# Routed experts and a quantised FFN on one core: the order of the start rewritten, the last tile transposed on TensorE

## The chip, the cores and the metric

One core of one Trainium2 chip runs one program. The metric is the device time of the run in microseconds, the median over several executions.

## What is computed

Input x has 4 x 512 = 2048 rows (tokens) of 512. Each token belongs to one of E = 4 experts by its id; an expert uses one 512 x 512 matrix three times (gate, up, down). A BitNet FFN with 2048 hidden columns follows.

```python
def xattn(hidden, token_ids, W):            # W = ctx, (4, 512, 512)
    expert_ids = minimum(clip(token_ids, 0, 24999) // 6250, 3)
    for e in range(4):
        g = silu(hidden @ W[e].T)
        y = (g * (hidden @ W[e].T)) @ W[e].T
        out = where(expert_ids == e, y, out)

def ffn(x, w_gate, w_up, w_down, ln_weight):
    # bit_linear: x rounded to 127 levels by its row maximum, w to -1, 0, 1 by its mean
    h = silu(bit_linear(x, w_gate)) * bit_linear(x, w_up)
    h = ln_weight * h * rsqrt(mean(h * h) + 1e-6)
    return bit_linear(h, w_down)

x = x + xattn(layernorm(x), token_ids, ctx)
x = x + ffn(layernorm(x), w_gate, w_up, w_down, ln_weight)
```

## The kernel before

The order of each engine is written out by hand, and semaphores join the engines. Each engine is a queue: what waits at its head holds all behind it.

**Start.** VectorE (DVE) sorts the 2048 tokens by expert. GpSimd (POOL) gathers the sorted rows with indirect DMAs, one per slot of 128 rows: NS = 19 slots, three extra ones for tiles that two experts share (`gather(s)`, L455). The expert matrices come in by SyncE's queue (SP), and TensorE (PE) transposes them in 16 groups of four 128x128 fp32 transposes (`transpose_group(g)`, L809) into PSUM banks of the table `CT_BANK`. ScalarE (ACT) writes each group as fp16 (`group_hi`, L629) and DVE writes what the rounding left (`group_lo`, L1172). Both need a scale from the largest norm: `norms` on ACT, `norms_diagonal(g)` on DVE, one fp32 product on PE (`spread_norms`), then `scales(g)` on DVE (L1057), a chain of ten tiny instructions whose first result for others is the column C_SC and whose last three are the columns Z, H and Y. `scales(0)` serves the first three experts, `scales(1)` the fourth. `keep_warm(n)` issues n products that nobody reads.

**Slots.** For each slot s: `slot_stats` (DVE, three instructions), `slot_r` (POOL: a power and a product), `slot_xn` (ACT: the normalised rows), `slot_xt` (PE: four transposes), `slot_xh` (ACT) and `slot_xl` (DVE: high and low part), `slot_z` (PE: 12 products), `slot_silu` (ACT), `slot_h` (DVE), `slot_ht`, `slot_hh`, `slot_hl`, `slot_y` (12 products), `slot_add` (DVE). From slot 3 on the scales are read per slot from three tables that POOL makes in nine instructions when all six columns of both scales stand (`slot_tables`, L472). Beside the slots ACT sums the FFN weights (`weight_abs`) and POOL makes them ternary.

**FFN.** 16 tiles of 128 rows, u = 0 to 15. In step u PE does the gate and up products of tile u, in four parts, between them the down product (`down`, L993, 16 products in four parts) of tiles u-3 and u-2. For a tile, DVE makes h (`hidden`, L1371), POOL multiplies by ln_weight (`weigh`, L524), ACT sums squares (`square`), DVE takes the maximum over two halves (`hidden_max`), POOL makes the root (`h_scalars`: p_v, p_r) and later two scale factors (`h_steps`: p_a, p_d; p_d waits for the result of the tile two before, whose factor it overwrites), DVE the factor v_f (`hidden_factor`), ACT rounds to int16 (`tile_qi`, L738), DVE converts to bf16 (`hidden_q`, L1409), SP transposes by DMA (`tile_qT`, L393), PE multiplies, DVE adds the row (`result`, L1417) into one of two buffers, and POOL scatters it (`scatter`, L553). `result` waits until the buffer's scatter of two tiles before has landed. In the last tile the rounding and the DMA transpose go in two halves, and PE runs KEEP_WARM = 14 unread products at L1018 ahead of `down` of that tile.

Of the kernel before, what the change touches and what calls it, by code (L numbers as in the profile page):

```python
# [22 lines left out]
ROOT_SCALE = QMAX / QUANT_EPS  # L23


def routed_experts_then_quantised_ffn(
# [34 lines left out]
    with ctx:  # L61
# [20 lines left out]
        half_neg = sb("half_neg", [P, 1], F32)  # L82
        warm = sb("warm", [P, 1], F32)
# [110 lines left out]
        CT_BANK = [4, 5, 2, 3, 6, 7, 2, 3, 6, 7, 6, 7, 6, 7, 2, 1]  # L194
# [87 lines left out]
        qT_first = sem("qT_first")  # L282
# [59 lines left out]
        KEEP_WARM = 14  # L342
# [15 lines left out]
        def halves(u):  # L358


            if u == NT - 1:
                return [(i, slice(i * F // 2, (i + 1) * F // 2), slice(i * FK // 2, (i + 1) * FK // 2)) for i in range(2)]
            return [(0, slice(0, F), slice(0, FK))]
# [9 lines left out]
        def _(sp):  # L373
# [19 lines left out]
            def tile_qT(u, par):  # L393
# [7 lines left out]
                for i, cols, chunks in halves(u):  # L401
                    if i:
                        sp.wait_ge(q_ok, u + 1 + i)
                    first_half = len(halves(u)) == 2 and i == 0
                    sp.dma_start_transpose(out=qT[par][:, chunks, :], in_=qh[:, cols]).then_inc(
                        qT_first if first_half else qT_ok[par], 16)
# [15 lines left out]
            def step(u, par):  # L422
                if live(u + 1):
                    tile_qxT(u + 1, 1 - par)
                if live(u - 1):
                    tile_qT(u - 1, 1 - par)
# [11 lines left out]
        def _(pool):  # L438
            nc.gpsimd.memset(half_neg[:, :], -0.5).then_inc(consts, 1)
            nc.gpsimd.iota(tpos_i, [[1, CPP]], base=0, channel_multiplier=CPP).then_inc(consts, 1)  # L440
# [141 lines left out]
            def step(u, par):  # L582
# [15 lines left out]
                if live(u - 3):  # L598
# [7 lines left out]
        def _(act):  # L606
# [131 lines left out]
            def tile_qi(u, par):  # L738
# [4 lines left out]
                for _, cols, _ in halves(u):  # L743
                    nc.scalar.activation(qi[:, cols], hw[par][:, cols], ACT.Copy, scale=sh[:, par, 12:13]).then_inc(qi_ok, 1)  # L744
# [32 lines left out]
            def step(u, par):  # L777
# [9 lines left out]
                if live(u - 1):  # L787
# [748 lines left out]
```

## Time and profile before

| | us |
|---|---|
| median of 3 runs | 334.93 (334.66 to 337.38) |
| the profiled execution | 335.37 |
| its span | 333.6 |
| TensorE busy in the span | 304.5 (91%) |
| VectorE, GpSimd, ScalarE busy | 243.4, 231.5, 215.8 |

The span runs from the first to the last instruction; 1.8 us of the profiled time lie around it. Times in rows are us from its start. A bracket at a row's end is the idle time of that engine just before, and who ended it; "issue" is a wait that nothing in the profile explains. The modelled end of a matmul overlaps the next start, so pitches are taken from start to start. "x4" joins four instructions in one row.

### The profile page before, as it was taken

The numbers are of one execution on the slowest core, as the hardware profiler recorded it, in microseconds if no ns is written. First come the engines' busy times: TensorE is split into PE (matmuls) and PEld (weight loads), VectorE is DVE, ScalarE is ACT, GpSimd is POOL, SyncE is SP. The second block draws the span as 40 slices with busy tenths as digits, with TensorE's granted clock in tenths as the row PEclk, the third lists the DMA queues.
The fourth block names the chain that finished last, engine by engine and source line by source line (L and its number), as shares of the span: only waits on it lengthen the run. The fifth ranks groups of instructions, "written<-read, shape, count | busy, mean of one in ns | idle before, by whom it ended". The sixth has DMA issues, their size and how long they took to land. (4 is left out here: it accounts for less than half of the span.)

```text
span 333.6 us, 5619 instructions
## 1 busy us (share of the span) xinstructions
PE 304.5 (91%) x1501; PEld 151.1 (45%) x1502; DVE 243.4 (73%) x559; ACT 215.8 (65%) x303; POOL 231.5 (69%) x297
## 2 busy tenths in 40 slices
PE   1779989999999999969789999999999999999962
PEld 1526645555455555534334444444444444444421
DVE  5787875766874666735887988988989889877630
ACT  3566759767666745414679777788677786776520
POOL 2356655137677678923787799899799997899731
PEclk9989999999999999999999999999999999999999
DMA  6899599006999397740034324444235443354360
GB/s 214 324 305 391 192 310 372 8 0 96 278 211 236 64 119 199 123 83 18 16 64 79 75 67 99 107 90 88 73 88 111 95 81 80 81 110 94 75 149 31
DMA packets 77712, 44.16 MB, mean 132 GB/s; under 512 B 68145, under 2 KB 68145, under 8 KB 77553
## 3 DMA queue, kind: packets, MB, share of 16 engines
q1 hardware_dynamic: 74880, 34.62, 44.1%
q0 software_dynamic: 2800, 9.18, 7.9%
q8 instruction: 14, 0.23, 0.3%
q14 instruction: 18, 0.14, 0.1%
HBM read 22.81 MB, written 4.19 MB: 81 GB/s over the span
## 5 line engine op out<-in xcount | busy, mean ns | idle before, releaser
L989 PE MATMUL psum<-WT,STAGE 128*128 128x512 bf16 x512 | 120.0, 379 | 4.5 <-DMA STAGE<-STAGE 2.6
L529 POOL TENSOR_TENSOR STAGE<-STAGE 128x512 f32<-128x512 f32 x64 | 81.4, 1272 | 24.3 <-DVE STAGE L1379 23.9
L989 PEld LDWEIGHTS psum<-WT,STAGE 128*128 128x128 bf16 x512 | 49.9, 98 | 65.4 <-DVE STAGE L1379 2.9
L1004 PE MATMUL psum<-WT,CT 128*128 128x512 bf16 x256 | 64.6, 379 | 4.2 <-DMA CT<-STAGE 4.2
L1379 DVE SCALAR_TENSOR_TENSOR STAGE<-psum,sx,STAGE 128x512 f32<-128x512 f32 x64 | 47.9, 748 | 17.6 <-PE psum L989 8.5
L724 ACT ACTIVATE STAGE<-psum,sx 128x512 f32<-128x512 f32 x64 | 43.2, 676 | 17.7 <-PE psum L989 17.6
L897 PE MATMUL psum<-CT,xT 128*128 x228 | 53.6, 386 | 0.1
L897 PE MATMUL psum<-CT,hT 128*128 x228 | 52.3, 379 | 0.9 <-issue 0.9
L744 ACT ACTIVATE STAGE<-STAGE,sh 128x2048 int16<-128x2048 f32 (+1 forms) x17 | 32.2, 1901 | 28.3 <-DVE sh L1407 28.3
L1004 PEld LDWEIGHTS psum<-WT,CT 128*128 128x128 bf16 x256 | 24.8, 98 | 35.2 <-DMA CT<-STAGE 5.7
L1386 DVE TENSOR_REDUCE sh<-STAGE 128x1 f32<-128x1024 f32 x32 | 38.6, 1206 | 0.3 <-POOL STAGE L529 0.3
L735 ACT ACTIVATE CT<-STAGE 128x1024 bf16<-128x1024 f32 x32 | 33.7, 1053 | 2.7 <-DVE STAGE L1379 2.4
L465 POOL TENSOR_TENSOR rx<-ve,half_neg 128x1 f32<-128x1 f32 x19 | 10.6, 555 | 35.4 <-DVE ve L1191 35.3
L897 PEld LDWEIGHTS psum<-CT,xT 128*128 128x128 f16 x228 | 22.6, 99 | 24.7 <-issue 2.9
L897 PEld LDWEIGHTS psum<-CT,hT 128*128 128x128 f16 x228 | 22.3, 98 | 24.6 <-issue 1.6
L1226 DVE SCALAR_TENSOR_TENSOR h_a<-psum,h_scale,g_a 128x512 f32<-128x512 f32 x16 | 12.0, 751 | 27.6 <-ACT g_a L627 26.4
L572 POOL TENSOR_SCALAR STAGE<-STAGE,wscale 128x2048 int32<-128x2048 f32 x12 | 23.7, 1976 | 1.2 <-DVE wscale L1452 1.2
L558 POOL DMA_INDIRECT out_dram<-CT,idx x16 | 17.0, 1064 | 10.6 <-DVE CT L1423 8.1
L578 POOL TENSOR_SCALAR w_tern<-STAGE 128x2048 bf16<-128x2048 int32 x12 | 22.7, 1893 | 1.0
L751 ACT ACTIVATE w_junk<-STAGE 128x2048 bf16<-128x2048 f32 x12 | 22.9, 1908 | 0.0
L660 ACT ACTIVATE hT<-psum 128x512 f16<-128x512 f32 x19 | 11.3, 596 | 16.0 <-PE psum L890 15.8
L1415 DVE CAST STAGE<-STAGE 128x2048 bf16<-128x2048 int16 (+1 forms) x17 | 11.5, 678 | 12.9 <-ACT STAGE L744 12.9
(157 smaller groups left out, 406.0 us busy)
## 6 DMA issues: line engine op xcount, KB each, us to landing
STAGE<-experts_dram SPq DMA_DIRECT2D x4, 1024.0 KB, 9.6
STAGE<-w_gate_dram SPq DMA_DIRECT2D x8, 512.0 KB, 8.9
STAGE<-w_up_dram SPq DMA_DIRECT2D x8, 512.0 KB, 8.0
STAGE<-w_down_dram SPq DMA_DIRECT2D x8, 512.0 KB, 5.0
STAGE<-ln_weight_dram SPq DMA_DIRECT2D x1, 1024.0 KB, 5.4
CT<-STAGE SPq DMA_TRANSPOSE x17, 4.3
X<-x_dram,idx POOLq DMA_INDIRECT x16, 6.5
STAGE<-STAGE SPq DMA_TRANSPOSE x16, 2.4
```

The costliest lines, as they stand in the source:

```text
L529: nc.gpsimd.tensor_tensor(hw[par][:, c * D:(c + 1) * D], h[:, c * D:(c + 1) * D], lnw[:, c * D:(c + 1) * D], ALU.mult).then_inc(hw_ok, 1)
L572: nc.gpsimd.tensor_scalar(w_chunk(c).bitcast(I32), w_chunk(c), col(wscale, c // WN), 0.0, ALU.mult, ALU.add).then_inc(w_int, 1)
L578: nc.gpsimd.tensor_scalar(w_tern[c % 2][:, :], w_chunk(c).bitcast(I32), 1.0, -1.0, ALU.min, ALU.max).then_inc(w_q, 1)
L724: nc.scalar.activation(g_b[n % RING], gate_ps[pair(n)], ACT.Silu, scale=sx[:, par, 6:7]).then_inc(gs_ok, 1)
L735: nc.scalar.activation(junk, h[:, half * F // 2:(half + 1) * F // 2], ACT.Square, scale=float(F) ** -0.5 / ROOT_SCALE, accum_out=sh[:, par ...
L744: nc.scalar.activation(qi[:, cols], hw[par][:, cols], ACT.Copy, scale=sh[:, par, 12:13]).then_inc(qi_ok, 1)
L751: nc.scalar.activation(w_junk[:, :], w_chunk(c), ACT.Abs, accum_out=col(wsum, c)).then_inc(w_abs, 1)
L897: last = nc.tensor.matmul(ps, rows[:, part * KC + k, :], CT[:, bass.ds(off + (cpart * KC + k) * D, D)], start=(part == 0 and cpart == 0 an ...
L989: last = nc.tensor.matmul(ps[pair(n)].rearrange("p (c i) -> p c i", i=P), qxT[par][:, k, :], block_w[:, k, :, :], start=(k == 0), stop=(k ...
L1004: last = nc.tensor.matmul(d_ps[par].rearrange("p (c i) -> p c i", i=P), qT[par][:, k, :], rows_w[:, k, :, :], start=(k == 0), stop=(k == F ...
L1379: nc.vector.scalar_tensor_tensor(h[:, c * D:(c + 1) * D], up_ps[pair(n)], sx[:, par, 7:8], g_b[n % RING], ALU.mult, ALU.mult).then_inc(hb_ ...
L1386: nc.vector.tensor_reduce(sh[:, par, 5 + half:6 + half], hw[par][:, half * F // 2:(half + 1) * F // 2], AXX, ALU.max, apply_absolute_value ...
```

## The change

Start: `norms_diagonal(0)` stands ahead of small sums on DVE. The Z, H and Y columns leave `scales` for a new `scale_columns(g)`: for 0 behind two `group_lo`, for 1 behind `slot_xl(3)`; the first mask and two sums come later. `slot_stats(4)` goes ahead of `scales(1)`, `slot_r(4)` ahead of the tables and of two gathers, `slot_xn(4)` ahead of `slot_hh(2)`. Transpose group 6 goes into bank 1 and right behind the first scale product, group 7 behind `slot_xt(0)`, group 8 ahead of `slot_ht(0)`. `keep_warm` is 9, 6 and 10 where it was 6, 12 and 2.

Last tile: DVE takes the maximum in finer pieces, rounds all four 512-column blocks in fp32 by adding 1.5 x 2^23 (`hidden_q_last`), PE transposes the 16 blocks of 128 in fp32, and ACT and DVE take two banks each to bf16 and subtract the constant again (`last_out`). The int16 and bf16 copies, both DMA transposes and the 14 unread products go. The scatter of tile 12 moves behind `h_steps(15)`. A variable is renamed from `last` to `done_by`; those lines are left out here.

```diff
-        CT_BANK = [4, 5, 2, 3, 6, 7, 2, 3, 6, 7, 6, 7, 6, 7, 2, 1]
+        CT_BANK = [4, 5, 2, 3, 6, 7, 1, 2, 6, 7, 6, 7, 6, 7, 2, 1]
...
-        KEEP_WARM = 14
+        LAST_PS = [bank[b] for b in (5, 7, 2, 3)]
...
@@ gpsimd
-            for s in range(12, 15):
-                gather(s)
+            gather(12)
+            slot_r(4)
+            gather(13)
+            gather(14)
             slot_tables()
-            slot_r(4)
             slot_r(5)
...
                     h_steps(u - 1, 1 - par)
+                if live(u - 1) and last(u - 1):
+                    scatter(u - 4, par)
...
-                if live(u - 3):
+                if live(u - 3) and not last(u):
                     scatter(u - 3, 1 - par)
@@ scalar
             group_hi(5)
+            group_hi(6)
             slot_silu(0)
-            group_hi(6)
             slot_xh(1)
             group_hi(7)
             slot_hh(0)
+            group_hi(8)
             slot_xn(2)
-            group_hi(8)
...
+            slot_xn(4)
             slot_hh(2)
-            slot_xn(4)
...
+            def last_out(c):
+                act.wait_ge(round_ok, 1)
+                act.wait_ge(last_t, c + 1)
+                act.wait_ge(d_ok, NT - 2)
+                nc.scalar.activation(qT[(NT - 1) % 2][:, c * KC:(c + 1) * KC, :], LAST_PS[c].rearrange("p (k t) -> p k t", k=KC),
+                                     ACT.Identity, bias=round_neg[:, :]).then_inc(last_act, 1)
...
+            last_out(0)
+            last_out(2)
@@ tensor
-            keep_warm(6)
+            keep_warm(9)
+            spread_norms(0)
+            keep_warm(6)
+            transpose_group(6)
+            keep_warm(10)
-            spread_norms(0)
-            keep_warm(12)
...
             slot_xt(0)
-            keep_warm(2)
+            transpose_group(7)
             pe.wait_ge(off_ok, NX + 1)
             slot_z(0)
-            transpose_group(6)
-            transpose_group(7)
             slot_xt(1)
+            transpose_group(8)
             slot_ht(0)
-            transpose_group(8)
             transpose_group(9)
...
+            def last_transposes(c):
+                pe.wait_ge(last_q, c + 1)
+                pe.wait_ge(hb_ok, NC * NT)
+                for k in range(KC):
+                    a = (c * KC + k) * P
+                    done_by = nc.tensor.transpose(LAST_PS[c][:, k * P:(k + 1) * P], h[:, a:a + P], ident)
+                done_by.then_inc(last_t, 1)
...
-                    for _ in range(KEEP_WARM):
-                        last = nc.tensor.matmul(y_ps[0], qT[1 - par][:, 0, :], WT[:, down0:down0 + D], start=True, stop=True)
-                    last.then_inc(kept_warm, 1)
+                    for c in range(NC):
+                        last_transposes(c)
@@ vector
+            def scale_columns(g):
+                sc = SCALES[g]
                 nc.vector.tensor_scalar(col(sc, Z_SC), col(sc, RR), 2.0**-14 / XN_SCALE, None, ALU.mult).then_inc(scale_cols, 1)
...
             group_lo(0)
             group_lo(1)
+            scale_columns(0)
+            group_lo(2)
             slot_stats(1)
-            group_lo(2)
             group_lo(3)
             slot_xl(0)
             group_lo(4)
             group_lo(5)
+            group_lo(6)
             slot_stats(2)
             slot_h(0)
-            group_lo(6)
...
             slot_add(0)
+            slot_stats(4)
             scales(1)
             slot_h(2)
...
             slot_xl(3)
+            scale_columns(1)
             slot_hl(2)
-            slot_stats(4)
             slot_stats(5)
...
+            def hidden_q_last(u, par):
+                dve.wait_ge(v_f, u + 1)
+                dve.wait_ge(sq_ok, 2 * (u + 1))
+                for c in range(NC):
+                    cols = slice(c * D, (c + 1) * D)
+                    nc.vector.tensor_scalar(h[:, cols], hw[par][:, cols], sh[:, par, 12:13], ROUND,
+                                            ALU.mult, ALU.add).then_inc(last_q, 1)
...
+            def last_out(c):
+                dve.wait_ge(last_t, c + 1)
+                dve.wait_ge(d_ok, NT - 2)
+                nc.vector.tensor_scalar(qT[(NT - 1) % 2][:, c * KC:(c + 1) * KC, :],
+                                        LAST_PS[c].rearrange("p (k t) -> p k t", k=KC),
+                                        -ROUND, None, ALU.add).then_inc(last_dve, 1)
```

GpSimd, around the tables (L480 to L484), before. L465 and L468 are `slot_r`, the DMA rows are gathers.

```order
L456 DMA X1<-x_dram,idx 128x512 x3
L480 TENSOR_SCALAR WT<-is_b,scales1 128x19 [waits off_ok,scale_cols]
...
L484 TENSOR_TENSOR y_scale<-y_scale,WT 128x19 [waits of_a_ok,of_b_ok]
L465 TENSOR_TENSOR rx<-ve,half_neg 128x1 [waits xn_ok,ln_ve]
L468 TENSOR_SCALAR nmr<-mv,rx 128x1 [waits ln_r]
L465 TENSOR_TENSOR rx<-ve,half_neg 128x1 [waits xn_ok,ln_ve]
L468 TENSOR_SCALAR nmr<-mv,rx 128x1 [waits ln_r]
L456 DMA X1<-x_dram,idx 128x512 x4
```

The `slot_r` of slots 4 and 5 both stand behind the tables, four gathers behind them. The same place in the changed kernel:

```order
L456 DMA X1<-x_dram,idx 128x512
L465 TENSOR_TENSOR rx<-ve,half_neg 128x1 [waits xn_ok,ln_ve]
L468 TENSOR_SCALAR nmr<-mv,rx 128x1 [waits ln_r]
L456 DMA X1<-x_dram,idx 128x512 x2
L480 TENSOR_SCALAR WT<-is_b,scales1 128x19 [waits off_ok,scale_cols]
...
L484 TENSOR_TENSOR y_scale<-y_scale,WT 128x19 [waits of_a_ok,of_b_ok]
L465 TENSOR_TENSOR rx<-ve,half_neg 128x1 [waits xn_ok,ln_ve]
L468 TENSOR_SCALAR nmr<-mv,rx 128x1 [waits ln_r]
L456 DMA X1<-x_dram,idx 128x512 x4
```

One `slot_r`, that of slot 4, stands ahead of the tables; that of slot 5 and four gathers still stand behind them, and the next `slot_r` (6) behind those.

VectorE in the changed kernel, from the added `slot_stats(4)` (L1216 to L1224) through `scales(1)` (L1091 to L1109) to the three columns (L1114 to L1117).

```order
L1216 BN_STATS st<-X1 128x6 [waits ln_mv,x_in4]
L1220 BN_AGGR mv<-st 128x2 [waits xn_ok,ln_bn]
L1224 TENSOR_SCALAR ve<-mv 128x1 [waits ln_r,ln_mv]
L1091 TENSOR_REDUCE nsq<-psum 128x1 [waits nmax_ok]
...
L1259 SCALAR_TENSOR_TENSOR h_a<-psum,scales0,g_a 128x512 [waits scale_cols,ht_ok,g_ok]
L1209 SCALAR_TENSOR_TENSOR CT<-psum,scales1,CT 128x512 [waits ct_hi,c_scale_ok]
L1209 SCALAR_TENSOR_TENSOR CT<-psum,scales1,CT 128x512 [waits ct_hi] x3
L1230 TENSOR_TENSOR xT1<-psum,xT1 128x512 [waits xh_ok]
L1114 TENSOR_SCALAR scales1<-scales1 128x1
L1115 TENSOR_SCALAR scales1<-scales1 128x1
L1117 TENSOR_SCALAR scales1<-scales1 128x1
```

Before, the three statistics stood behind `slot_hl(2)`, and the three columns directly behind the last row of `scales(1)`.

GpSimd's end in the changed kernel: `h_scalars(15)`, `h_steps(15)`, then the scatters of tiles 12 to 15. Before, the scatter of tile 12 stood ahead of all these rows.

```order
L539 TENSOR_SCALAR sh<-sh 128x1 [waits v_f,sq_ok]
L541 TENSOR_TENSOR sh<-sh,half_neg 128x1 [waits p_v]
L548 TENSOR_SCALAR sh<-sh 128x1 [waits p_r,v_m]
L552 TENSOR_SCALAR sh<-sh,wq127 128x1 [waits res_ok,p_a]
L559 DMA out_dram<-CT,idx 2048x512 [waits res_ok,out_ok0]
L559 DMA out_dram<-CT,idx 2048x512 [waits res_ok,out_ok1]
L559 DMA out_dram<-CT,idx 2048x512 [waits res_ok,out_ok0]
L559 DMA out_dram<-CT,idx 2048x512 [waits res_ok,out_ok1]
```

What moved: the scatter of tile 12 is now the first of four in a row behind the factors of tile 15.

## Rows read from the trace of the kernel before

**Rows 1.** Windows of the whole core: us, busy PE, PEld, DVE, ACT, POOL, clock, DMA, GB/s

```profile
260.00:280.00 20.00, 20.00 (x95) 9.04 (x93) 17.52 (x37) 14.42 (x21) 17.21 (x23) 1.00 0.42 93
...
9.00:10.00 1.00, 1.00 (x7) 1.00 (x6) 1.00 (x1) 0.03 (x1) 0.00 (x0) 1.00 1.05 406
...
23.00:24.00 1.00, 1.00 (x3) 0.50 (x4) 0.87 (x2) 0.99 (x2) 0.86 (x1) 0.50 1.05 399
```

**Rows 2.** Chain that ended last, its end: start us, us, what

```profile
319.18 4.79 DMA CT<-STAGE
323.97 0.05 issue
324.01 3.64 PE psum L1004 x16
...
327.68 0.76 DVE CT L1423
```

**Rows 3.** Timeline of PE, start of the kernel: start us, us, engine, line, what

```profile
21.57 0.65 PE L876 MATMUL psum<-ident,xn 128*128 128x128 f32 x4 [2.37 <-ACT xn L652]
...
23.00 4.04 PE L897 MATMUL psum<-CT,xT 128*128 x12
...
40.15 1.91 PE L829 MATMUL psum<-ident,STAGE 128*128 128x128 f32 x16
...
49.36 0.66 PE L876 MATMUL psum<-ident,xn 128*128 128x128 f32 x4 [1.43 <-ACT xn L652]
...
56.93 0.60 PE L876 MATMUL psum<-ident,xn 128*128 128x128 f32 x4
```

**Rows 4.** Timeline of DVE, start of the kernel

```profile
25.75 0.68 DVE L1183 BATCH_NORM_STATS2 st<-WT 128x6 f32<-128x512 f32 x1
...
27.80 0.75 DVE L1226 SCALAR_TENSOR_TENSOR h_a<-psum,scales,g_a 128x512 f32<-128x512 f32 x1 [0.95 <-ACT g_a L627]
...
39.91 0.29 DVE L1062 TENSOR_REDUCE nsq<-psum 128x1 f32<-128x128 f32 x1 [0.83 <-PE psum L854]
...
44.84 0.68 DVE L1197 TENSOR_TENSOR xT<-psum,xT 128x512 f16<-128x512 f32 x1
```

**Rows 5.** Timeline of POOL and ACT: tables, `slot_r` of slots 5 and 6, `slot_xn(6)`

```profile
41.91 0.38 POOL L480 TENSOR_SCALAR WT<-is_b,scales 128x19 f32<-128x19 f32 x1
...
45.02 0.22 POOL L484 TENSOR_TENSOR y_scale<-y_scale,WT 128x19 f32<-128x19 f32 x1
...
48.56 0.56 POOL L465 TENSOR_TENSOR rx<-ve,half_neg 128x1 f32<-128x1 f32 x1
...
54.48 0.59 POOL L465 TENSOR_TENSOR rx<-ve,half_neg 128x1 f32<-128x1 f32 x1
...
55.70 0.82 ACT L652 ACTIVATE xn<-X,nmr,rx 128x512 f32<-128x512 f32 x1
```

**Rows 6.** Timeline of all engines, the last 20 us

```profile
313.63 1.27 POOL L529 TENSOR_TENSOR STAGE<-STAGE 128x512 f32<-128x512 f32 x1 [1.22 <-DVE STAGE L1379]
...
314.72 3.63 PE L1004 MATMUL psum<-WT,CT 128*128 128x512 bf16 x16 [0.29 <-DMA CT<-STAGE]
...
316.62 0.58 POOL L540 TENSOR_TENSOR sh<-sh,half_neg 128x1 f32<-128x1 f32 x1
...
317.43 0.75 DVE L1423 SCALAR_TENSOR_TENSOR CT<-psum,sh,X 128x512 f32<-128x512 f32 x1
...
319.09 1.07 POOL L558 DMA_INDIRECT out_dram<-CT,idx  x1 [0.45 <-issue]
...
329.21 0.96 POOL L558 DMA_INDIRECT out_dram<-CT,idx  x1 [6.42 <-DVE CT L1423]
```

**Rows 7.** Groups of DVE by line and form: count, busy us, mean ns of one

```profile
L1093 DVE TENSOR_SCALAR WT<-ident,nsq 128x128 f32<-128x128 f32 x2 | 0.6, 280 | 0.0
...
L1100 DVE CAST WT<-WT 128x128 f32<-128x128 int32 x1 | 0.2, 220 | 0.0
```

**Rows 8.** The scatters of L558: time to landing

```profile
DMA to landing us min/median/max: 2.7/2.8/4.6
```

More of the change, by code:

```diff
@@ L356, in past, with last @@
             return u >= n
[L358 to L363, printed above, removed]
+        def last(u):
+            return u == NT - 1
         def pair(n):
@@ L400, in tile_qT @@
                     sp.wait_ge(y_ok, NS)
[L401 to L406, printed above, removed]
+                sp.dma_start_transpose(out=qT[par], in_=qh).then_inc(qT_ok[par], 16)
             sp.wait_ge(x_in[0], 16)
@@ L424, in step @@
                     tile_qxT(u + 1, 1 - par)
-                if live(u - 1):
+                if live(u - 1) and not last(u - 1):
                     tile_qT(u - 1, 1 - par)
@@ L742, in tile_qi @@
                     act.wait_ge(q_ok, u)
-                for _, cols, _ in halves(u):
-                    nc.scalar.activation(qi[:, cols], hw[par][:, cols], ACT.Copy, scale=sh[:, par, 12:13]).then_inc(qi_ok, 1)
+                nc.scalar.activation(qi, hw[par], ACT.Copy, scale=sh[:, par, 12:13]).then_inc(qi_ok, 1)
+            def last_out(c):
[4 more added lines that the diff above has]
+                                     ACT.Identity, bias=round_neg[:, :]).then_inc(last_act, 1)
             def weight_abs(t):
@@ L786, in step @@
                     silu(u, par, 1)
-                if live(u - 1):
+                if live(u - 1) and not last(u - 1):
                     tile_qi(u - 1, 1 - par)
@@ L988, in gate_up @@
                     for k in range(KC):
-                        last = nc.tensor.matmul(ps[pair(n)].rearrange("p (c i) -> p c i", i=P), qxT[par][:, k, :],
+                        done_by = nc.tensor.matmul(ps[pair(n)].rearrange("p (c i) -> p c i", i=P), qxT[par][:, k, :],
                                                 block_w[:, k, :, :], start=(k == 0), stop=(k == KC - 1))
-                    last.then_inc(done, 1)
+                    done_by.then_inc(done, 1)
             def down(u, par, part):
-                if len(halves(u)) == 2 and part == 0:
-                    pe.wait_ge(qT_first, 16)
-                elif part == (NC // 2 if len(halves(u)) == 2 else 0):
+                if last(u):
+                    if part % 2 == 0:
+                        pe.wait_ge(last_act, part // 2 + 1)
+                    else:
+                        pe.wait_ge(last_dve, part // 2 + 1)
+                elif part == 0:
                     pe.wait_ge(qT_ok[par], 8 * (u - par) + 16)
@@ L1292, in _ @@
             group_lo(8)
+            nc.vector.tensor_scalar(tau_i[:, :], xsum[0:1, NX:], float(D), None, ALU.mult).then_inc(chain, 1)
+            nc.vector.tensor_reduce(xsum[:, 0:NX], t1, AXX, ALU.add).then_inc(chain, 1)
             group_lo(9)
+            done[0] += 2
             slot_h(1)
@@ L1301, in _ @@
             slot_hl(1)
+            dve.wait_ge(chain, done[0])
+            dve.wait_ge(scale_cols, 3)
+            nc.vector.tensor_scalar(mask[:, 0:NX], xsum[:, 0:NX], col(SCALES[0], Y_SC), None, ALU.mult).then_inc(mask_ok, 1)
             dve.wait_ge(mask_ok, 1)
             slot_add(0)
+            slot_stats(4)
             scales(1)
@@ L1471, in step @@
                     tile_stats(u + 2, par)
-                if live(u - 1):
+                if live(u - 1) and not last(u - 1):
                     hidden_max(u - 1, 1 - par, 1)
@@ L1477, in step @@
                     tile_qx(u + 1, 1 - par)
-                if live(u - 1):
+                if live(u - 1) and last(u - 1):
+                    hidden_all_last(u - 1, 1 - par)
+                elif live(u - 1):
                     hidden_both(u - 1, 1 - par)
@@ L1484, in step @@
                     hidden_factor(u - 1, 1 - par)
+                if live(u - 1) and last(u - 1):
+                    hidden_q_last(u - 1, 1 - par)
                 if live(u):
@@ L1488, in step @@
                     result(u - 3, 1 - par)
-                if live(u - 1):
+                if live(u - 1) and last(u - 1):
+                    last_out(1)
+                    last_out(3)
+                elif live(u - 1):
                     hidden_q(u - 1, 1 - par)
@@ L1498, in step @@
                     tile_inv(u + 2, par)
-                if live(u):
+                if live(u) and last(u):
+                    hidden_max(u, par, 0)
+                    hidden(u, par, 3)
+                elif live(u):
                     hidden(u, par, 3)
```

80 lines of the change are left out of this document (50 added, 30 removed).

## The prediction

> **What bounds the kernel now.** I read the windows first. In the steady part, TensorE (PE) is busy for all of a 20 us window and every other engine has idle time [rows 1]. So time is won only where PE waits: at the start, at the passage into the FFN, and at the end. The passage (PE waits some 2.6 us for the first DMA transpose of the FFN) hangs on GpSimd's (POOL's) work in the last slots, which runs slot by slot; it moves with PE as one block, and no edit touches it. What is won at the start therefore arrives at the end in full, once PE is full again at about 57 us.
>
> The end is in the chain of waits: after the first half of the last tile is rounded, the DMA transpose takes 4.79 us, then 16 products 3.64, the row sum 0.76 [rows 2]; the last scatter starts at 329.21 [rows 6] and the span ends 4.39 later. PE had finished the products of tile 14 at 318.35 (they start at 314.72) [rows 6] and ran unread products into the wait.
>
> At the start the timeline of PE shows two waits for normalised rows, 2.37 us ahead of slot 0 and 1.43 ahead of slot 4, and the 12 products of slot 0 taking 4.04 us [rows 3], part of them at the lower clock, 1.2 GHz: the granted clock at 23 us is 0.50 [rows 1]. PE had been mostly idle since its warm products ended.
>
> **The start, up to slot 3.** The diagonal stands ahead of small sums, 0.6 us; three columns and the first mask leave the way to the first statistics, 0.4 to 0.5. The rows of slot 0 come 1.0 to 1.1 earlier. More warm products and group 6 fill the wait, so I expect the 12 products at 2.4 GHz, in 2.76 us instead of 4.04, ending at about 24.9 instead of 27.0. But who needs them? Their reader makes h on DVE at 27.80, after 0.95 idle [rows 4]. In the changed order DVE has group 6's low part (0.67) ahead of the third statistics. The second statistics don't come earlier (two low parts, the columns and a third low part stand ahead of them), and with them the rows of slot 1, which ScalarE (ACT) makes ahead of groups 4 to 6. So the third statistics start at 25.75 + 0.7 = 26.45 [rows 4], last 1.07 with their two short ones, and h starts at 27.5: 0.3 earlier, not 2. The warm clock in itself is worth nothing: even the old 4.04 us would end at 26.1 and be hidden by DVE. Group 8 now goes into PE's wait for h, 0.5 (16 transposes take 1.91, four a quarter) [rows 3]; slot 1's products start 0.7 earlier, and this 0.6 to 0.7 lasts to the product for the second scale.
>
> **The start, slots 4 to 6.** At 39.91 DVE starts `scales(1)` after 0.83 idle [rows 4]. Now the mask (0.2) and `slot_stats(4)` (1.1) come ahead of it: they overfill the idle time by about 0.5, while PE's product is 0.6 earlier. `scales(1)` starts at 39.75 or so, 0.15 earlier. It is followed as before by four groups and `slot_xl(3)`; the last starts at 44.84 before [rows 4], and 0.3 earlier now, since the columns are out of the way. Slot 4's rows are ready at 44.5, so PE's 1.43 wait goes, and slot 4's transposes start at about 47.5 instead of 49.36 [rows 3]. This far the change wins 1.9.
>
> What is late next is the fourth scale's three columns: made at about 45.3 to 45.65 instead of 41.6. POOL's tables wait for them. Before, these ran from 41.91 to 45.24 [rows 5] and POOL then idled. Now they run from 45.9 to 49.25. Behind them in POOL's queue stand `slot_r(5)`, four gathers, `slot_r(6)`. Before, `slot_r(5)` began at 48.56 and `slot_r(6)` at 54.48, 5.92 later [rows 5], all POOL's own time. Now: 49.3, 55.2, and its two instructions (0.95) end at 56.15. ACT needs it for the rows of slot 6 (0.82) [rows 5], which so end at 57.0, and PE's transposes of slot 6 start at 57.05. Before they started at 56.93 [rows 3], right behind PE's earlier work. PE will have slot 4's products done by 55.2 and waits 1.8 us. It has `slot_y(3)` queued behind, and ACT the next silu behind the rows. **Start: +0.1**, the two waits won and handed back. Its bounds: -0.5 if DVE follows PE without loss, +0.8 if `scales(1)` starts 0.5 later than before.
>
> The other edits cost nothing here: `slot_r(4)` ahead of two gathers delays rows that are needed 30 us later; ACT's moved rows fill idle time. SP loses two issues and gains no wait.
>
> **The end.** The order of events, in times of before:
> - POOL's last `weigh` runs 313.63 to 314.90 [rows 6]. The scatter of tile 12 no longer follows, and the root, at 316.62 before [rows 6], comes to 315.35 to 315.95.
> - DVE takes the last maximum over 512 columns, 0.67 instead of 1.2, then three small ones: v_f at 316.4 (317.5 before).
> - Four roundings on DVE, fp32, SBUF to SBUF, with a column as factor. The trace has none of 512 columns. Bounds: a 128-column one took 280 ns, a cast of 128 columns 220 [rows 7]; going on at two elements per cycle, as 280 ns fits (150 fixed, 67 for 128, 60 for the column operand), gives 0.48. The other bound is one per cycle with PSUM, 0.75 [rows 6]. I take 0.45 to 0.48: q ends at 318.3, with 0.75 at 319.4.
> - PE: products of tile 14 end as before; the next may start at 318.2. 16 transposes at the pitch of [rows 3], 1.74 start to start: the down products start at 319.95, for either duration of the roundings. ACT's part (0.6) and DVE's (0.74) are ready block by block.
> - 16 products, 3.64: 323.6, against 327.65 before. That is 4.0.
>
> What is late next is the output queue. The four roundings push the result of tile 13 (317.43 before [rows 6]) to 318.3 to 319.0. `h_steps(15)` waits for it, ending 319.35; only then go the scatters of tiles 12 and 13, at about 319.7 and 321.1, each 1.07 plus 0.3 apart. They land 2.8 after their start [rows 8] (the 4.6 fell beside the DMA transpose that is gone): 322.5 and 323.9. The result of tile 15 needs the second one's buffer, so it starts at 323.95, not 323.6, and ends 324.7; with 0.78 from result to scatter, and the scatter of tile 14 just ahead, the last starts at 325.3 to 325.6. Plus 4.39: the span ends at 329.7 to 330.0. **End: -3.75.**
>
> **Sum.** Against its own time: 335.37 + 0.1 - 3.75 = 331.7. The profiled execution is 0.44 above the median, so for the median 334.93 - 3.65 = **331.3**.
>
> At one place a page speaks to a term. The Trainium skill, "VectorE: DVE Perf Modes", section "The perf-mode tier table (the rule you actually need)", gives an fp32 `tensor_scalar` from SBUF twice the rate, and one from PSUM the plain rate. By it the sum is the one above; the 128-column row agrees and no run shows 512 columns.
>
> **Rivals.**
> 1. *The start's gain is kept.* If ACT or POOL don't hold slot 6 (tables shorter, gathers quicker), the 1.9 of slot 4 arrives: 329.4. For it speaks that PE's wait for slot 4 surely goes; against it the 5.92 us of POOL's own time, which nothing in the change shortens. Chance 0.17.
> 2. *The output queue takes more.* Roundings at 0.75 put the result of tile 13 at 319.4 to 320.1, `h_steps` at 320.5, the scatters at 320.9 and 322.3, landing 325.1; the span ends at 331.1, and the time is 332.4. Against it stands the 280 ns row. Chance 0.15.
> 3. *Slower: the clock.* If PE's clock falls to 1.2 GHz during the fp32 transposes of the end, its 16 products take 7.1 instead of 3.64, +3.4; if it also falls in the new wait for slot 6, another +1.3, as slot 0 shows [rows 3]. Both give 336.0; one alone leaves 332.6 or 334.7. It decides from both on. Against it: at 9 to 10 us PE does nothing but such transposes and the clock is 1.00 [rows 1]. Chance 0.02 for both, 0.05 for one. The Trainium skill, "TensorE: Matmul & The Clock Gate", section "Part 4: PE-mode transpose", says that transposes don't count as PE being busy; by that rule the +3.4 comes. The window at 9 us doesn't bear it out.
>
> Likeliest, 0.61: 331.3, own range 330.4 to 332.2.
>
> **How the numbers follow.** About 1% (3.35 us, the line at 331.6) is what a measurement tells from no change. Faster by over 1%: rival 1 (0.17) and six in ten of the likeliest (0.37), 0.54. Slower by over 1%: 0.02, for a clock that falls more often than in rival 3. The rest, 0.44, lies within 1%. The range of 8 in 10 goes from rival 1's 329.4 to rival 2's 332.5.
>
> **What would show it.** PE idle ahead of slot 4 gone, and a new idle of 1 to 2 us ahead of slot 6's transposes, released by ACT's `slot_xn(6)`, itself by POOL's `slot_r(6)`: right. That wait missing, with the FFN 1.5 to 2 us earlier: rival 1. At the end: transposes right behind tile 14's products, 5.4 us from there to the last product, the roundings at 0.48 or 0.75, the last result waiting for a scatter. Wrong would be a clock below 1.00 beside the last products, or PE waiting for the roundings.

## The result and the profile after

| | before | changed |
|---|---|---|
| median of 20 executions each, same chip | 335.56 us | 334.44 us |
| lowest to highest | 334.05 to 338.93 | 333.24 to 336.47 |
| profiled execution (its span) | 335.37 (333.6) | 333.69 (332.0) |

The ratio is 0.9947 (95% interval 0.9922 to 0.9973): faster by 0.5%, where 331.3 us was predicted, 1.1% below, with a range up to 332.5.

The start, from the timeline of PE (start us, us, what, in brackets the idle time before and who ended it), answers to [rows 3]:

```profile
20.50 0.65 PE L894 MATMUL psum<-ident,xn 128*128 128x128 f32 x4 [0.20 <-ACT xn L655]
...
21.97 2.76 PE L915 MATMUL psum<-CT,xT 128*128 x12 [0.38 <-ACT xT L647]
...
28.12 0.66 PE L908 MATMUL psum<-ident,h_a 128*128 128x128 f32 x4 [2.28 <-DVE h_a L1259]
...
47.33 0.60 PE L894 MATMUL psum<-ident,xn 128*128 128x128 f32 x4
...
56.53 0.66 PE L894 MATMUL psum<-ident,xn 128*128 128x128 f32 x4 [1.66 <-ACT xn L655]
```

The waits ahead of slots 0 and 4 are gone and the 12 products of slot 0 take 2.76 us, at a granted clock of 1.00 (2.4 GHz). Two new waits stand there: 2.28 us for h of slot 0 (0.25 before) and 1.66 for the rows of slot 6. At 57.43 PE starts `slot_y(3)`, before at 57.42: against this trace of the kernel before, what was won is handed back. Behind slot 6's wait stands the chain that was forecast, in the timelines of POOL and ACT [rows 5]: the first table, `slot_r(6)`, `slot_xn(6)`.

```profile
45.45 0.37 POOL L480 TENSOR_SCALAR WT<-is_b,scales 128x19 f32<-128x19 f32 x1 [2.41 <-DVE scales L1117]
...
54.68 0.59 POOL L465 TENSOR_TENSOR rx<-ve,half_neg 128x1 f32<-128x1 f32 x1
...
55.67 0.81 ACT L655 ACTIVATE xn<-X,nmr,rx 128x512 f32<-128x512 f32 x1 [2.03 <-POOL nmr L468]
```

The last transposes of the slots start at 145.89, before at 145.92. The passage into the FFN is where the traces part. The timeline of PE, then its windows (us, busy PE, PEld, DVE, ACT, POOL, granted clock, DMA, GB/s):

```profile
149.10 3.47 PE L1008 MATMUL psum<-WT,STAGE 128*128 128x512 bf16 x8 [2.61 <-DMA STAGE<-STAGE]
152.36 1.82 PE L915 MATMUL psum<-CT,hT 128*128 x7
```

```profile
149.00:150.00 1.00, 0.90 (x3) 0.43 (x4) 0.00 (x0) 0.00 (x0) 0.00 (x0) 0.62 0.00 0
150.00:151.00 1.00, 1.00 (x4) 0.30 (x2) 0.00 (x0) 0.04 (x1) 0.00 (x0) 0.50 0.00 0
151.00:152.00 1.00, 1.00 (x4) 0.37 (x3) 0.00 (x0) 1.00 (x2) 0.00 (x0) 0.50 0.06 16
```

The wait is that of before (2.62), but here the clock fell behind it to 0.50 (1.2 GHz): eight products took 3.47 us instead of 1.89. Such a stretch at 0.50 is called a fall below. It is exposed when the products that it slows lie on the path, and then it makes everything later.

The end, from the chain that ended last [rows 2] and the timelines of DVE and POOL [rows 6]:

```profile
312.67 4.44 DMA CT<-STAGE
317.11 0.05 issue
317.16 3.63 PE psum L1026 x16
320.79 1.75 PE psum L1038 x16
322.53 3.47 PE psum L1026 x16
326.00 0.02 issue
326.02 0.76 DVE CT L1493
```

```profile
308.33 1.10 DVE L1466 TENSOR_TENSOR sh<-sh 128x1 f32<-128x1 f32 x1
...
317.84 1.68 DVE L1449 TENSOR_SCALAR STAGE<-STAGE,sh 128x512 f32<-128x512 f32 x4
...
327.55 0.96 POOL L559 DMA_INDIRECT out_dram<-CT,idx  x1 [0.77 <-DVE CT L1493]
```

From the first product of tile 14 to the end of the span it is now 14.84 us, before 18.88: 4.04 won. The last tile's order is the forecast one, at a clock of 1.00. But tile 14's products start at 317.16 instead of 314.72. Of these 2.44 us some 1.3 come from the passage. The other 1.1 are PE's longer wait for tile 14 (1.39 us, before 0.29), nearly all of it from tile 14's maximum on DVE, 1.10 us instead of 0.16, while POOL's `weigh` ran beside it (308.15 to 309.41).

So the mechanisms came, and yet 331.3 did not. The mean granted clock of a whole execution tells more. Of 32 executions of the changed kernel (20 here, 12 in a second series):

```
granted clock     executions   us
0.996             1            331.88
0.991 to 0.993    16           333.16 to 333.95
0.986 to 0.988    13           334.94 to 335.52
0.982             2            336.47 to 336.57
```

Steps of about 1.6 us, and the one execution on the top step is 0.2 us from the sum for the profiled execution (331.7).

### The profile page after: what moved, and what is told of

It is laid out like the page before. It is cut to its first block and busy times, and to the rows that moved or that the text cites. A ratio compares the mean times of both kernels' runs of the same rounds, so it can differ in the third digit from the quotient of the medians.

```text
span 332.0 us, 5644 instructions
## 1 busy us (share of the span) xinstructions
PE 304.8 (92%) x1509; PEld 152.2 (46%) x1509; DVE 245.9 (74%) x565; ACT 214.8 (65%) x303; POOL 231.3 (70%) x298
## 5 line engine op out<-in xcount | busy, mean ns | idle before, releaser
L1008 PE MATMUL psum<-WT,STAGE 128*128 128x512 bf16 x512 | 121.5, 383 | 4.5 <-DMA STAGE<-STAGE 2.6
L915 PE MATMUL psum<-CT,xT 128*128 x228 | 52.4, 379 | 0.8 <-DVE CT L1209 0.4
L746 ACT ACTIVATE STAGE<-STAGE,sh 128x2048 int16<-128x2048 f32 x15 | 30.0, 2003 | 25.2 <-DVE sh L1478 25.2
L1421 DVE TENSOR_REDUCE sh<-STAGE 128x1 f32<-128x1024 f32 x31 | 37.4, 1206 | 0.0
L465 POOL TENSOR_TENSOR rx<-ve,half_neg 128x1 f32<-128x1 f32 x19 | 10.6, 555 | 33.2 <-DVE ve L1224 33.2
L630 ACT ACTIVATE g_a<-psum,z_scale 128x512 f32<-128x512 f32 x16 | 11.0, 686 | 16.6 <-PE psum L915 14.3
```

The source lines that it names most:

```text
L746: nc.scalar.activation(qi, hw[par], ACT.Copy, scale=sh[:, par, 12:13]).then_inc(qi_ok, 1)
L915: done_by = nc.tensor.matmul(ps, rows[:, part * KC + k, :], CT[:, bass.ds(off + (cpart * KC + k) * D, D)], start=(part == 0 and cpart == 0 ...
L1008: done_by = nc.tensor.matmul(ps[pair(n)].rearrange("p (c i) -> p c i", i=P), qxT[par][:, k, :], block_w[:, k, :, :], start=(k == 0), stop= ...
L1421: nc.vector.tensor_reduce(sh[:, par, 5 + half:6 + half], hw[par][:, half * F // 2:(half + 1) * F // 2], AXX, ALU.max, apply_absolute_value ...
```

## Experiments

Theory A: the sum was right, and falls of the clock behind PE's waits stand on top of it. Theory B: something fixed, such as tile 14's chain, holds the time.

The kernels ran in four series, each beside the kernel before, whose medians there were 335.2, 336.9, 337.6 and 337.05 us. A ratio therefore holds within its series, and medians of different series compare only roughly. The kernel before at a clock of 0.997 or 0.998 took 333.65 to 334.42 in the three series that have such executions (334.2 by the median of six): that is its time without an exposed fall.

**The edits of the start alone, and of the end alone.** The diff cut in two: `head_only` has the new order of the start with the old last tile, `tail_only` the old start with the new last tile.

> The kernel before with only the start of the changed one; the last tile as before. Theory: the two waits won at the start are handed back at slot 6, so the transposes of slot 6 start within 0.5 us of 56.9 and the kernel is the same as before within 0.3%. Rival (the start's gain is kept, and something else ate it in the changed kernel): slot 6 starts at 55.0 and the kernel is 1.5 to 2 us faster.

> The kernel before with only the last tile of the changed one; the start as before. Theory: from the first product of tile 14's down part to the end of the span it takes 14.8 us instead of 18.9, so 4.0 us are won, less what a late transpose of tile 14 takes (0 or 1.1 us): 330.5 to 332 us by the median, ratio 0.988 to 0.992. Rival (the new end costs something that the start hides): ratio 0.995.

Start alone: 340.24 us (339.0 to 341.25), ratio 1.0126 (1.0068 to 1.0184). End alone: 333.0 (330.09 to 334.21), 0.9908 (0.9873 to 0.9943). In the profile of the end alone, tile 14 to the end of the span takes 15.22 us, 3.66 less than before, as the sum said (3.75). Its median of 333.0 still misses the 330.5 to 332 that was expected: five executions lie at 330.09 to 331.71, six above 333 at a lower mean clock. The start alone *costs*, far more than anything in the sum. Its profile has three falls: behind the wait for h, at the passage, and at the last products, here in the timeline of PE with the window beside it:

```profile
321.40 3.19 PE L1025 MATMUL psum<-WT,CT 128*128 128x512 bf16 x14
328.16 5.19 PE L1011 MATMUL psum<-WT,CT 128*128 128x512 bf16 x16 [3.58 <-DMA CT<-STAGE]
```

```profile
328.00:330.00 2.00, 1.84 (x5) 0.73 (x6) 0.00 (x0) 0.00 (x0) 0.00 (x0) 0.50 0.42 151
```

The DMA transpose ahead of them took 5.70 us instead of 4.79 [rows 2], and PE's wait behind the unread products was 3.58 us. In the trace of the kernel before it was 2.64, and no fall followed.

**Unread products at the passage.** In the changed kernel (`d_warm`) and in the one before (`b_warm`):

```diff
             slot_ht(NS - 1)
+            for _ in range(12):
+                nc.tensor.matmul(z_ps[1], xT[1][:, 0, :], CT[:, 0:D], start=True, stop=True)
```

> The changed kernel with 12 unread products in PE's wait of 2.6 us at the passage into the FFN. Theory: the clock fell to 1.2 GHz behind that wait, which cost 1.65 us; with the products it stays at 1.00 and the median falls by 1 to 1.7 us against the changed kernel, ratio 0.990. Rival (the fall has nothing to do with PE's wait): the window behind the wait still shows 0.50 in the same share of executions, ratio 0.995.

> The kernel before with the same 12 unread products at the passage. Theory: the kernel before meets the same fall in some of its executions, so it gains too, 0.5 to 1.6 us by the median, ratio 0.995 to 0.999. Rival (only the changed kernel is exposed to it): ratio 1.000.

Changed: 333.66 (331.78 to 336.07), 0.9937 (0.9899 to 0.9975). Before: 335.44 (333.88 to 335.96), 0.9996 (0.9967 to 1.0026). Neither moved, against an expected gain of 1 to 1.7 and of 0.5 to 1.6 us. In the profile of the changed one the passage is at 1.00, but the fall stands elsewhere, behind the wait for slot 6 (timeline of PE, windows):

```profile
56.52 0.66 PE L894 MATMUL psum<-ident,xn 128*128 128x128 f32 x4 [1.66 <-ACT xn L655]
57.42 4.45 PE L915 MATMUL psum<-CT,hT 128*128 x12 [0.24 <-issue]
```

```profile
56.00:58.00 2.00, 1.24 (x6) 0.77 (x7) 0.86 (x2) 1.83 (x4) 0.00 (x0) 0.88 0.78 294
58.00:60.00 2.00, 2.00 (x6) 0.70 (x5) 1.93 (x5) 1.70 (x2) 0.37 (x1) 0.50 0.04 14
```

Covering one wait of several is no test of the clock: nine of the twelve executions of the changed kernel still lie at 332.9 to 333.9.

**The changed kernel again, the maximum as a reduction, early columns, and four edits together.**

> The changed kernel once more, as the partner of the three other kernels of this call, and to see whether its reading repeats. Theory A (falls of the clock behind short waits decide the executions): the median lies at 334 to 335 again, with single executions in steps of about 1.5 us, and in this profile the clock falls at one or two places of 28 us, 56 us and 149 us, not necessarily the same as in the first profile of it. Theory B (the time is lost in a fixed place, in the chain of tile 14): the product of tile 14 for the output starts 1.1 us late again whatever the clock does, its maximum of two columns on DVE taking 1.1 us instead of 0.16.

333.9 (331.88 to 336.57), 0.9948 (0.9912 to 0.9984): it repeats. This profile has PE's waits of 2.28, 1.65 and 2.60 us and no fall behind any of them, and no late tile 14 (timeline of PE, of DVE):

```profile
314.65 3.63 PE L1026 MATMUL psum<-WT,CT 128*128 128x512 bf16 x16 [0.24 <-DMA CT<-STAGE]
```

```profile
306.97 0.16 DVE L1466 TENSOR_TENSOR sh<-sh 128x1 f32<-128x1 f32 x1
...
322.88 1.61 DVE L1493 SCALAR_TENSOR_TENSOR CT<-psum,sh,X 128x512 f32<-128x512 f32 x2 [2.13 <-DMA out_dram<-CT,idx]
```

It is the 331.88. Theory B in its fixed form falls. The last results now wait for the output's scatter, as the sum had it, and from tile 14 to the end it takes 15.45 us, where the sum had 15.1; when tile 14 is late (14.84), part of its lateness disappears in this wait.

```diff
-                nc.vector.tensor_tensor(s[:, 7:8], s[:, 5:6], s[:, 6:7], ALU.max).then_inc(v_m, 1)
+                nc.vector.tensor_reduce(s[:, 7:8], s[:, 5:7], AXX, ALU.max).then_inc(v_m, 1)
```

> The changed kernel; the maximum of the two columns of maxima (two operands in SBUF, on DVE) is taken by a reduction over the two columns (one operand). Theory B (that instruction waits for POOL's weigh beside it: 1.10 us instead of 0.16 in tile 14, and the transfer of tile 14's codes is 1.1 us late): it takes 0.15 to 0.2 us in every tile, PE waits for tile 14 not 1.39 but about 0.3 us, and the time is about 1.1 us below that of the changed kernel. Rival: the instruction's time is given back behind it (the transfer is late for another reason, such as the scatter on POOL or ACT's rounding): it is short, PE's wait of 1.39 stays, and the time is as that of the changed kernel within 0.3 us.

335.25 (333.68 to 336.22), 0.9958 (0.9926 to 0.9989): no gain. The instruction took 0.15 us and PE waited 0.29 for tile 14, but here no `weigh` ran beside it, and two falls (at 28 and at 60 us) decided this profile. For the same clock (0.992) the times are those of the changed kernel.

```diff
             # DVE
+            scale_columns(1)
             ...
-            scale_columns(1)
```

> The changed kernel; the three columns of the fourth scale are made right behind that scale (DVE, 0.4 us) and not behind four low parts and the low rows of slot 3. My reading of the new wait (columns, POOL's tables, slot_r(5), four gathers, slot_r(6), rows of slot 6): POOL's tables start at 41.4 to 42 instead of 45.45, slot_r(6) then no longer holds slot 6, PE's wait of 1.66 us ahead of the transposes of slot 6 (56.53) is gone, they start at about 55, and the time falls by 1.4 to 1.9 us; if the clock also falls behind that wait in some executions, by 0.3 to 0.8 more in the median. Rival: the gain of the start is lost later whatever the columns do (the last slots hang on POOL slot by slot): PE's work is earlier at 57 us, but the FFN's first product starts at 151 to 152.4 as before and the time is unchanged.

331.59 (329.53 to 333.16), 0.986 (0.9809 to 0.9911). PE's wait for slot 6 is 0.58, and every level is some 2 us lower: 331.3 to 331.6 at 0.992, 333.0 to 333.2 at 0.987. The forecast chain behind slot 6 (columns, tables, POOL's queue) is shown by moving its first member, and some 2 us arrive at the end.

> The changed kernel with four edits together: eight unread products of PE ahead of the transposes of h of slot 0 (a wait of 2.28 us there), the columns early as in the kernel just before, twelve unread products ahead of the FFN's first product (a wait of 2.6 us), and the maxima by a reduction. If falls of the clock behind these waits, slot 6's wait and tile 14's chain are what held the change's time, nothing of these is left: granted clock 0.993 or more in nearly all executions, and 334.4 minus 1.1 (tile 14) minus 1.5 (slot 6) minus about 1 (one fall fewer on the mean) = 330.5 to 331.5. If only the clock decides, 333; if the last slots give the start's gain back, 332.

329.07 (328.77 to 330.13), 0.9794 (0.9749 to 0.9839): below both kernels in each of its executions, and below the 330.5 to 331.5 expected. Its timeline of PE:

```profile
28.10 0.66 PE L908 MATMUL psum<-ident,h_a 128*128 128x128 f32 x4 [0.55 <-DVE h_a L1263]
...
54.54 0.66 PE L894 MATMUL psum<-ident,xn 128*128 128x128 f32 x4 [0.58 <-ACT xn L655]
```

From the first scale's product to the last transposes of the slots it takes 128.40 us; the changed kernel, with the columns late, took 130.41 and 130.36 in its two profiles, neither of which has a fall in this stretch.

**All waits filled, nothing else.** The changed kernel with eight unread products ahead of the transposes of h of slot 0, seven ahead of slot 6's, twelve at the passage (`w_all`), then with the reduction as well (`w_red`).

```diff
             transpose_group(8)
+            for _ in range(8):
+                nc.tensor.matmul(y_ps[1], xT[0][:, 0, :], xT[0][:, 0:KC, :], start=True, stop=True)
             slot_ht(0)
...
                 slot_z(t)
+                if t == 4:
+                    for _ in range(7):
+                        nc.tensor.matmul(z_ps[1], xT[0][:, 0, :], xT[0][:, 0:KC, :], start=True, stop=True)
```

> The changed kernel, with unread products of PE in its three waits and nothing else: eight ahead of the transposes of h of slot 0 (2.28 us), seven ahead of the transposes of slot 6 (1.66), twelve ahead of the FFN's first product (2.6). The order and the waits of all other work stay. Theory A (the change's time is that of my sum, and falls of the clock behind these three waits stand on top of it): the granted clock is 0.995 or more in nearly all executions, these lie within 0.5 us of the 331.9 that the changed kernel had in its one execution without a fall, and the ratio to the kernel before is 0.985 to 0.992. Theory B (something else holds it, and the clock only goes with it): clock as said, but the time stays at 333.5 to 334.5.

333.08 (331.6 to 334.73), 0.9893 (0.984 to 0.9947). Three executions at 0.995 to 0.999 took 331.6 to 331.75; three at 0.992 took 334.4 to 334.7. So A is half shown: another place must be open, 3 us dear.

> The changed kernel with its three waits filled and with the maximum of two columns by a reduction. With the waits filled, half the executions took 331.6 to 331.8 and half 334.4 to 334.7 at a granted clock of 0.992. If the slower half has its fall behind the new wait for tile 14's codes (1.37 us, since the maximum took 1.10 us beside POOL's weigh), the reduction takes that wait away and all executions lie at 331.3 to 332. If the fall comes elsewhere, half of them stay at 334.5.

331.82, all six executions between 331.67 and 331.84; 0.9864 (0.9827 to 0.9901). The order and the waits for real work are those of the changed kernel, and it takes what the sum said for the profiled execution (331.7), every time. The reason I gave for the reduction does not hold, though. The maximum is short now, and yet PE waits for tile 14 (timeline of PE), because this time the DMA transpose took 5.3 us instead of the 4.2 of `after_again`:

```profile
315.14 3.63 PE L1033 MATMUL psum<-WT,CT 128*128 128x512 bf16 x16 [1.33 <-DMA CT<-STAGE]
```

Where the slower half of `w_all` lost its 3 us was not caught in a profile, and six executions beside six can't prove that the reduction is the cure.

**The start alone, with its waits filled.** `h_long` has 28 warm products instead of 14 ahead of the last products (`KEEP_WARM = 28`), `h_fills` these and the fills of `w_all`.

> The edits of the start alone (old end), and 28 instead of 14 warm products ahead of the last products of the kernel; the three other waits are as in the start alone. If the fall at the end (PE waits 3.58 us for the last DMA transpose, then 5.19 us for 16 products instead of 3.63) is one of its falls: 340.2 minus 1.6 = 338.6. If also the transposes' late landing (5.70 us instead of 4.79) goes with the products: 337.7. If the end's fall is not the rule: 340.

338.85 (337.43 to 340.13), 1.0042 (1.0012 to 1.0071); the start alone had 340.24 in another series. The end's fall is gone. Its profile shows what is left, behind the wait for h (timeline of PE, windows):

```profile
27.95 0.66 PE L896 MATMUL psum<-ident,h_a 128*128 128x128 f32 x4 [2.28 <-DVE h_a L1237]
...
28.88 4.44 PE L903 MATMUL psum<-CT,xT 128*128 x12
```

```profile
28.00:30.00 2.00, 2.00 (x11) 1.30 (x12) 1.88 (x4) 1.36 (x3) 1.53 (x3) 0.75 1.03 382
30.00:32.00 2.00, 2.00 (x6) 0.76 (x5) 1.54 (x4) 1.10 (x2) 1.62 (x2) 0.50 1.07 392
```

> The edits of the start alone (old end), with the same unread products in the three waits and 28 instead of 14 warm products ahead of the last products. With theory A the start's edits are worth nothing in themselves (their two waits won are handed back at slot 6), and the 340.2 of the start alone is made of falls of the clock at three or four exposed places of about 1.6 us each: now 334 to 335, at a clock of 0.995 or more. With theory B (the new start makes the later chain slower, by phase or by transfers that land late): 337 or more although the clock does not fall.

336.12 (335.75 to 338.58), 0.9992 (0.9961 to 1.0023). Eleven of the twelve executions lie below each one of `h_long`, and the median is 4.1 us below that of the start alone: most of that loss were falls. The ratio near 1 does not say that nothing is left, since most executions of the kernel before have falls too. The lowest here, 335.75, lies 1.6 above the lowest of the kernel before on this chip (334.15, at 0.998): without an exposed fall on either side, the new start is the slower one. That was not in the sum (334 to 335 was expected).

**The old start, with its waits filled.** `t_warm` is the end alone with the twelve products at the passage; `b_z0` is the kernel before with more warm products and nothing else; `t_best` is `t_warm` with both that edit and the reduction.

```diff
-            keep_warm(6)
+            keep_warm(13)
             spread_norms(0)
-            keep_warm(12)
+            keep_warm(21)
```

> The edits of the end alone (old start), with the twelve unread products ahead of the FFN's first product. The old start has its fall at 22 to 25 us, where DVE is what slot 0 hangs on and nothing is lost; the passage is covered. Theory A: nearly no exposed fall is left, 330.1 to 331.5 (the end's 3.75 below the 334 that the kernel before has without an exposed fall), as low as the edits at both ends together in their best execution or lower. Rival: the median stays at the 333 of the end alone, and its spread is of another origin.

331.94 (331.36 to 333.26), 0.9862 (0.9816 to 0.9909), where 330.1 to 331.5 was expected. The profile is that of the fastest execution, 331.36, and yet its mean clock is only 0.992. Its fall lies in unread products (timeline of PE, windows):

```profile
15.56 0.49 PE L866 MATMUL psum<-WT,ones_f 128*128 128x128 f32 x2 [1.85 <-DVE WT L1117]
15.88 4.33 PE L857 MATMUL psum<-WT 128*128 128x512 f16 x12
21.01 0.66 PE L888 MATMUL psum<-ident,xn 128*128 128x128 f32 x4 [0.80 <-ACT xn L654]
```

```profile
18.00:19.00 1.00, 1.00 (x4) 0.31 (x3) 0.93 (x5) 1.00 (x3) 0.00 (x0) 0.50 0.82 158
```

The 12 unread products take 4.33 us instead of 2.75 and fill part of the wait for slot 0's rows; the rows come at the same time, and the fall costs nothing.

> The kernel before, with 13 and 21 instead of 6 and 12 warm products ahead of the scale's product and of slot 0, and nothing else. My prediction held that the warm clock at the products of slot 0 (2.76 instead of 4.04 us) is worth nothing, since DVE is what h of slot 0 hangs on: then the time is that of the kernel before within 0.3 us. Rival, from two traces of the old start (from the product of the first scale to the last transposes of the slots 129.80 us with the lower clock at slot 0, 128.74 without it): the fall costs the kernel before 1.1 us in the executions that have it, so the time falls by 0.5 to 1.1, with most executions at 333.6 to 334.3.

336.06 (333.89 to 336.63), 0.997 (0.9941 to 1.0). The timelines of PE of the kernel before and of this one agree at the first scale's product, then part. Before:

```profile
16.12 0.49 PE L854 MATMUL psum<-WT,ones_f 128*128 128x128 f32 x2 [1.84 <-DVE WT L1093]
...
145.92 0.60 PE L890 MATMUL psum<-ident,h_a 128*128 128x128 f32 x4
```

With more warm products:

```profile
16.13 0.49 PE L854 MATMUL psum<-WT,ones_f 128*128 128x128 f32 x2 [0.33 <-DVE WT L1093]
...
23.00 2.76 PE L897 MATMUL psum<-CT,xT 128*128 x12 [0.34 <-ACT xT L644]
...
144.88 0.60 PE L890 MATMUL psum<-ident,h_a 128*128 128x128 f32 x4
```

So the products of slot 0 at the lower clock [rows 3] cost the kernel before 1.04 us. The median hardly shows it (most executions were expected at 333.6 to 334.3, two of twelve were there). The same profile has a fall at the passage (eight products in 3.29 us), and nine of the other executions have its mean clock too, 0.991 to 0.993.

> The edits of the end alone on the old start, with the warm products of the two other runs (13 and 21 ahead of slot 0, 12 ahead of the FFN) and the maximum by a reduction. If the new start is in itself 1.5 us slower than the old one once no fall is counted (30.1 less 28.7 after 100 us, from the product of the first scale to the last transposes of the slots), this lies 1.5 us below the changed kernel with its waits filled: 330.0 to 330.3 in nearly all executions, and above the 329.07 of the version with early columns. If the new start is worth something and only its falls hide it, this is not below 331.5.

329.88 (329.65 to 330.44), 0.9808 (0.977 to 0.9845), 1.9 below `w_red` in the same series. In the profiles without an exposed fall ahead of it, the last transposes of the slots start at 144.27 to 144.88 with the old start (four) and at 145.50 to 145.89 with the new one (five). The distance is there already at slot 6: `slot_r(6)` starts on POOL at 52.88 to 53.45 with the old start (`tail_only`, `t_best`, `b_z0`), at 54.28 to 54.68 with the new one, and at 52.68 in `g_all`, which has the columns early.

## Why the prediction was wrong

Point by point, by its own steps:

- **Slots 0 to 4: right.** Both waits are gone, the products take 2.76, h of slot 0 comes at 27.31 on DVE (27.5 forecast).
- **Slot 6: right** in place, size (1.66; 1.8 forecast) and cause; `e_cols` shows the cause.
- **The end: right.** 4.04 us won in the first profile and 3.43 in the second (18.88 less 15.45), for 3.75; the roundings start some 0.4 apart and take 0.48 each, 0.45 to 0.48 forecast. The Trainium skill's table ("VectorE: DVE Perf Modes", "The perf-mode tier table (the rule you actually need)") gives this form twice the rate; at 512 columns the trace agrees (0.48 us from SBUF, 0.69 for the `tensor_scalar` of `last_out` from PSUM).
- **The sum for the profiled execution** (331.7) is met by executions without an exposed fall, 331.88 and 331.67 to 331.84. As a sum from one trace to the next it was right; the medians are made of other executions.
- **The failed step is the clock: the sum put its falls at nothing, and rival 3 had their places and chances wrong.** It was given 0.02 and 0.05, for the transposes of the end and slot 6. At the transposes of the end the clock stayed at 1.00. "TensorE: Matmul & The Clock Gate", "Part 4: PE-mode transpose" in the Trainium skill says that transposes don't count as PE being busy in the same way; the fall that the prediction made of it came in no profile with the new end. But behind idle time of 1.66, 2.28 and 2.6 us the clock did fall: with the wait open, in 4 of 7 profiles behind the wait for h, in 2 of 6 behind slot 6's, in 4 of 9 at the passage. Each makes the products behind it 1.4 to 1.7 us longer. On the path those of the start cost 1.3 to 1.8 us each (130.3 us from the first scale's product to the last transposes without a fall, 131.6 to 132.1 with one, 133.55 with two), those at the passage some 1.0 to 2.5 (from there to the arrival of tile 14's codes 165.0 to 166.2 us without a fall, 166.7 to 167.8 with one). And 31 of 32 executions ran at a mean clock of 0.993 or less, the fall-free one at 0.996. The wait for h was in the prediction only as room for group 8, and the passage as "no edit touches it".
- **The base was read wrongly too.** "The warm clock in itself is worth nothing" holds for the new order, of which it was said: there DVE's own work holds h until 27.31. In the old order the fall cost its profile 1.04 us: PE starts the transposes of h of slot 0 at 28.60, with more warm products alone at 27.59 (`b_z0`), and with the new order at 28.12. So "+0.1" compared a new start without a fall with an old one that had one. Without exposed falls the start's edits lose 1.2 us (medians of the start times above) to 1.9 (`w_red` less `t_best`, which holds the late tile 14 of `w_red` too). The late columns are where: with them early the way from the first scale's product to the last transposes takes 128.40 us, with the old start 128.7 to 128.8, with the new one 130.3 to 130.4. The edits cover one place where the clock may fall, and open two.
- **The size of the miss** (an estimate from the medians above): 331.3, plus 0.6 since the kernel before has its median at 335.56 and not at 334.93, plus 1.3 since without exposed falls the change wins 2.35 (334.2 to 331.85) and not 3.65, plus 1.2 since falls put the median of the changed kernel 2.6 above that level and that of the kernel before 1.4. That gives the 334.4 measured.

What stands against this reading: the falls of single executions are known only by their mean clock, and that does not tell an exposed fall from one that costs nothing (`t_warm`). That a step of 1.6 us is one fall is shown only where a profile caught it, and the slower half of `w_all` stays unexplained. Why a fall follows one wait and not the next of the same length stayed open.

## To carry to other kernels

A wait of PE that is priced by its length alone is priced too low: behind it the clock may fall, and whether it does changes from execution to execution, so one clean profile says nothing against it. List the long waits, before and after a change (here the shortest with a fall behind it was 1.66 us; behind the 1.42 to 1.43 ahead of slot 4, in six profiles of the old start, none came), and fill those with unread products that no edit removes. Fill all: one filled place left the median where it was (`d_warm`, `b_warm`). And compare execution with execution without falls first: here that split a 0.5% result into an end worth 3.4 to 4.0 us and a start that costs more than a microsecond, which three early columns turn around.

## What the runs showed of the hardware

- The same instruction of two single columns on DVE takes 0.16 or 1.10 us in the same kernel. The long one began in a `weigh` of POOL (two SBUF operands; 308.15 to 309.41) and ended with it; the short one of `after_again` (306.97) was over before the next `weigh` began (307.17). As a reduction (one operand) it took 0.16 us inside a `weigh` in `w_red` (306.38, the `weigh` 306.20 to 307.46). "SBUF — State Buffer" in the Trainium skill, "Who interferes with whom", states this: a DVE instruction with two SBUF inputs contends with a GpSimd one that reads SBUF. The trace agrees.
- The DMA transpose of tile 14's codes took 4.2 us in `after_again` and 5.3 in `w_red`; that of the last half 4.79 before and 5.70 in `head_only`. What decides this stayed open.
